# Expert gate weights loaded as whole rows, their last 64 columns placed beside the up columns on chip

### What does this kernel compute?

```python
scores = softmax(xf @ gate_w)
_, sel = top_k(scores + expert_bias, 2)                # two experts per token
order = argsort(sel.reshape(-1), stable=True)
token_idx = order // 2
routed_in = xf[token_idx] * top_scores_sorted[:, None]
h = silu(ragged_dot(routed_in, w1, counts)) * ragged_dot(routed_in, w3, counts)   # w1 gate, w3 up: (8, 512, 448)
routed_out = ragged_dot(h, w2, counts)                 # w2: (8, 448, 512)
out = silu(xf @ sw1) * (xf @ sw3) @ sw2                # the shared expert
out = out.at[token_idx].add(routed_out)
```

### Which lines change?

The gate weights of a chunk come as one transfer of whole rows (448 columns, 1792 bytes) instead of two (64 columns of 256 bytes and 384 columns of 1536). They land 512 columns into a buffer row that is 1024 wide instead of 896. The 64 columns between up and gate are filled on chip: ScalarE copies the last 64 gate columns there as high parts and VectorE subtracts there, each as an instruction of its own ahead of the large one, which now takes twice 448 columns with a gap. The shared expert's weights are treated alike, once. To make room, the buffer `y` lies in `h_sb`, and the first use of it waits until `h_sb` is stored. The products are unchanged.

```diff
-PARTS = [(0, "up", slice(0, HID)), (HID, "gate", slice(MAIN, HID)), (GATE_AT, "gate", slice(0, MAIN))]
+WIDE = 2 * GATE_AT
+PARTS = [(0, "up"), (GATE_AT, "gate")]
+def both_of(w):
+    return w.rearrange("p (a n) -> p a n", a=2)[:, :, 0:HID]
+def tails_of(w):
+    return w[:, HID:GATE_AT], w[:, GATE_AT + MAIN:GATE_AT + HID]
...
-        raw = sb("eraw", [P, KC, 2 * HID])
+        raw = sb("eraw", [P, KC, WIDE])
...
-        y = sb("y", [P, HALVES, DIM])
+        y = h_sb[:, 0:HALVES, :]
...
-                        for at, w, cols in PARTS:
-                            sp.dma_start(raw[:, c, at:at + cols.stop - cols.start],
-                                         w13[w][bass.ds(e, 1), c * P:c * P + P, cols]
+                        for at, w in PARTS:
+                            sp.dma_start(raw[:, c, at:at + HID], w13[w][bass.ds(e, 1), c * P:c * P + P, :]
                                          .rearrange("a p n -> (a p) n")).then_inc(w_in[c], 16)
...
-                    act.wait_ge(w_in[c], 64 * (n + 1))
+                    act.wait_ge(w_in[c], 48 * (n + 1))
...
-                    act.copy(w13_hi[:, i, c], raw[:, c]).then_inc(w_hi_done, 1)
+                    act.copy(tails_of(w13_hi[:, i, c])[0], tails_of(raw[:, c])[1])
+                    act.copy(both_of(w13_hi[:, i, c]), both_of(raw[:, c])).then_inc(w_hi_done, 1)
...
-                    if half == 0 and not is_first(rear):
+                    if half == 0 and is_first(rear):
+                        act.wait_ge(h_stored, 16 * TILES)
+                    elif half == 0:
                         act.wait_ge(y_added, 16 * HALVES * r)
...
-                    dve.tensor_tensor(w13_lo[:, i, c], raw[:, c], w13_hi[:, i, c].bitcast(F32), ALU.subtract)
+                    dve.tensor_tensor(tails_of(w13_lo[:, i, c])[0], tails_of(raw[:, c])[1],
+                                      tails_of(w13_hi[:, i, c])[0].bitcast(F32), ALU.subtract)
+                    dve.tensor_tensor(both_of(w13_lo[:, i, c]), both_of(raw[:, c]),
+                                      both_of(w13_hi[:, i, c]).bitcast(F32), ALU.subtract)
```

More of the change, by code:

```diff
@@ L1130, in route_and_share @@
         spare = sb("spare", [P, SLOTS // P, DIM])
-        raw = sb("sraw", [P, KC, 2 * HID])
+        raw = sb("sraw", [P, KC, WIDE])
         raw2 = sb("sraw2", [P, MC, DIM])
-        w13_hi = sb("sw13_hi", [P, KC, 2 * HID], F32R)
-        w13_lo = sb("sw13_lo", [P, KC, 2 * HID], F32R)
+        w13_hi = sb("sw13_hi", [P, KC, WIDE], F32R)
+        w13_lo = sb("sw13_lo", [P, KC, WIDE], F32R)
         w2_hi = sb("sw2_hi", [P, MC, DIM], F32R)
@@ L1218, in _ @@
             sp.dma_start(bias_row[:], bias.partition_broadcast(P)).then_inc(consts_in, 16)
-            for at, w, cols in PARTS:
-                sp.dma_start(raw[:, :, at:at + cols.stop - cols.start],
-                             {"up": sw3, "gate": sw1}[w][:, cols].rearrange("(c p) n -> p c n", p=P)).then_inc(w_in, 16)
+            for at, w in PARTS:
+                sp.dma_start(raw[:, :, at:at + HID], {"up": sw3, "gate": sw1}[w].rearrange("(c p) n -> p c n", p=P))\
+                    .then_inc(w_in, 16)
             whole = HID // P
@@ L1393, in step @@
                     if i == TPU - 2:
-                        act.wait_ge(w_in, 16 * 5)
+                        act.wait_ge(w_in, 16 * 4)
                     for c in ((0, 1), (2, 3))[i - (TPU - 2)]:
-                        act.copy(w13_hi[:, c, :], raw[:, c, :]).then_inc(w_hi_done, 1)
+                        act.copy(tails_of(w13_hi[:, c, :])[0], tails_of(raw[:, c, :])[1])
+                        act.copy(both_of(w13_hi[:, c, :]), both_of(raw[:, c, :])).then_inc(w_hi_done, 1)
                 if known(u) and u == 1 and i < MC:
@@ L1559, in step @@
                         dve.wait_ge(w_hi_done, c + 1)
-                        dve.tensor_tensor(w13_lo[:, c, :], raw[:, c, :], w13_hi[:, c, :].bitcast(F32), ALU.subtract)\
-                            .then_inc(w_lo_done, 1)
+                        dve.tensor_tensor(tails_of(w13_lo[:, c, :])[0], tails_of(raw[:, c, :])[1],
+                                          tails_of(w13_hi[:, c, :])[0].bitcast(F32), ALU.subtract)
+                        dve.tensor_tensor(both_of(w13_lo[:, c, :]), both_of(raw[:, c, :]),
+                                          both_of(w13_hi[:, c, :]).bitcast(F32), ALU.subtract).then_inc(w_lo_done, 1)
                 if known(u) and u == 1 and i < MC:
@@ L1656, in _, with run_experts @@
                     add(v, j)
-def run_experts(nc, w1, w2, w3, ident, rows, table, expert_of, out, h_stored):
+def run_experts(nc, w1, w2, w3, ident, h_sb, rows, table, expert_of, out, h_stored):
     with ExitStack() as ctx:
@@ L1669, in run_experts @@
         w13 = {"up": w3, "gate": w1}
-        raw = sb("eraw", [P, KC, 2 * HID])
+        raw = sb("eraw", [P, KC, WIDE])
         raw2 = sb("eraw2", [P, MC, DIM])
-        w13_hi = sb("ew13_hi", [P, 2, KC, 2 * HID], F32R)
-        w13_lo = sb("ew13_lo", [P, 2, KC, 2 * HID], F32R)
+        w13_hi = sb("ew13_hi", [P, 2, KC, WIDE], F32R)
+        w13_lo = sb("ew13_lo", [P, 2, KC, WIDE], F32R)
         w2_hi = sb("ew2_hi", [P, 2, MC, DIM], F32R)
@@ L1996, in build @@
                         h_stored)
-        run_experts(nc, w1, w2, w3, ident, rows, table, expert_of, out, h_stored)
+        run_experts(nc, w1, w2, w3, ident, h_sb, rows, table, expert_of, out, h_stored)
 def constants(nc, ident):
```

### What did one profiled run look like?

The page is one execution under the profiler, slowest core; times in us unless marked ns, Lnnn a source line. Parts: engine busy times, 40 slices in busy tenths (PEclk is TensorE's granted clock), DMA queues, the critical chain, the costliest instruction groups (busy, mean ns, idle before and its releaser), DMA issues. The chain is left out here.

```text
span 2049.4 us, 35736 instructions
## 1 busy us (share of the span) xinstructions
PE 1880.5 (92%) x11009; PEld 1629.7 (80%) x11009; DVE 1320.9 (64%) x2677; ACT 1019.9 (50%) x2207; POOL 574.0 (28%) x910
## 2 busy tenths in 40 slices
PE   6998499999999999999999985899969999999997
PEld 4876388887888888888888874888859999999996
DVE  4998366766766767767667664455236666666663
ACT  3544254554554554654555553332126666666663
POOL 2555111111111101111111112120734544555542
PEclk9999699999999999999999995899989999999999
DMA  4343421121121121221211205563657888888883
GB/s 124 125 145 97 155 73 64 44 72 44 64 72 38 70 72 36 72 72 36 72 58 49 72 6 144 174 200 120 130 172 210 224 224 224 224 225 225 223 226 72
DMA packets 145517, 243.17 MB, mean 119 GB/s; under 512 B 43072, under 2 KB 96512, under 8 KB 140352
## 3 DMA queue, kind: packets, MB, share of 16 engines
q1 hardware_dynamic: 125840, 197.86, 31.6%
q0 software_dynamic: 19632, 44.75, 9.9%
HBM read 189.49 MB, written 53.06 MB: 118 GB/s over the span
## 5 line engine op out<-in xcount | busy, mean ns | idle before, releaser
L611 POOL TENSOR_TENSOR rs<-var,aminus_half 128x4 f32<-128x4 f32 (+2 forms) x128 | 129.1, 1009 | 870.2 <-DVE var L913 870.2
L746 PE MATMUL proj_ps<-aw_hi,o_t 128*128 (+3 forms) x768 | 248.4, 405 | 45.2 <-DVE normed L923 45.2
L746 PE MATMUL proj_ps<-aw_hi,hn 128*128 (+2 forms) x768 | 242.9, 398 | 20.3 <-DVE aw_lo L896 16.9
L1888 PE MATMUL egu_ps<-ext_hi,ew_hi 128*128 128x256 f32 x840 | 241.5, 287 | 4.0 <-DVE ext_lo L1951 4.0
L1888 PE MATMUL egu_ps<-ext_hi,ew_lo 128*128 128x256 f32 x840 | 237.8, 283 | 0.0
L1888 PE MATMUL egu_ps<-ext_lo,ew_hi 128*128 128x256 f32 x840 | 236.1, 281 | 0.0
L746 PEld LDWEIGHTS proj_ps<-aw_hi,o_t 128*128 128x128 f32 (+1 forms) x768 | 136.8, 185 | 79.3 <-DVE normed L923 49.0
L746 PE MATMUL kv_ps<-aw_hi,hn 128*92 (+1 forms) x1024 | 192.6, 286 | 5.0 <-DVE aw_lo L896 5.0
L1936 DVE TENSOR_TENSOR ew_lo<-eraw,ew_hi 128x896 fp32r<-128x896 f32 x120 | 130.8, 1090 | 67.0 <-ACT ew_hi L1830 67.0
L1888 PEld LDWEIGHTS egu_ps<-ext_hi,ew_hi 128*128 128x128 f32 x840 | 157.8, 188 | 15.1 <-issue 10.7
L746 PEld LDWEIGHTS proj_ps<-aw_hi,hn 128*128 128x128 f32 (+1 forms) x768 | 133.2, 185 | 43.4 <-issue 21.6
(11 more groups left out here) (220 smaller groups left out, 4714.8 us busy)
## 6 DMA issues: line engine op xcount, KB each, us to landing
hn<-normed_t SPq DMA_DIRECT2D x32, 1472.0 KB, 7.1
eraw<-in_L_ffn_w SPq DMA_DIRECT2D x120, 224.0 KB
eraw<-in_L_ffn_w SPq DMA_DIRECT2D x120, 192.0 KB
eraw<-in_L_ffn_w SPq DMA_DIRECT2D x90, 256.0 KB
sxt<-normed_t SPq DMA_DIRECT2D x8, 1472.0 KB, 8.0
normed_t<-ht POOLq DMA_DIRECT2D x16, 512.0 KB, 4.0
normed_t<-fht SPq DMA_DIRECT2D x16, 512.0 KB, 3.8
xin<-in_x SPq DMA_DIRECT2D x16, 460.0 KB
```

The source lines that it names most:

```text
L611: pool.tensor_tensor(rs[0:R, s, :], var[0:R, s, :], minus_half[0:R, :], ALU.pow)\
L746: mm = pe.matmul(out, lhs, rhs, start=start and n == 0, stop=stop and n == len(pairs) - 1)
L1888: mm = pe.matmul(gu_ps[:, m, k, :], lhs, rhs[:, i, c, :], start=c == 0 and q == 0, stop=c == KC - 1 and q == 2)
```

### How long did it take before?

| | |
|---|---|
| time, median of three | 2049.94 us |
| the profiled execution, its span | 2051.07 us, 2049.4 us |
| TensorE (PE) busy, whole span | 1880.5 us, 92% |
| VectorE (DVE), ScalarE (ACT) busy, whole span | 1320.9 us (64%), 1019.9 us (50%) |
| busy from 1600 to 1800 us | PE 200.00, DVE 137.32, ACT 125.39 us, DMA share 0.86 |
| one block there: gate and up, transposes, down | 10.27 + 0.87 + 5.81 us, one block every 16.95 us |
| ACT's waits for expert weights from DMA (L1823) | 20.5 us, four in all, all before the second block's product |
| PE's one wait at the start of the experts (L1898, for DVE) | 15.4 us |
| packets under 512 bytes, of all packets | 43072 of 145517 |

### Faster or slower?

About level: a run takes 0.42% more time than it did.

The changed kernel takes 2059.04 us (median of five runs, 2056.85 to 2060.11) against 2049.94 us: by the medians 9.1 us or 0.44% slower. The ratio of the means is 1.0042 (8.6 us), its 95% interval 1.0027 to 1.0057. That is above the range of the prediction. All ratios here are of means, all times medians, or single executions where that is said.

A forecast was written before the change was run, and what follows sets the result against it. TensorE was taken to set the pace through the experts, one block every 16.95 us. Waits of 5.8 us less 2 us gained at the starts gave 3.8 us more: 2053.7 us, range 2048.2 to 2057.8.

The forecast's parts named there:

- The wait itself: Transposes in each block: scaling 0.29 us later, TensorE waits about 0.2 us in each of 29 blocks, 5.8 us slower.
- The gain at the starts: First expert's and shared expert's weight loads: fewer packets and issues save together about 2 us, net of added work.
- the 20.5 us that ScalarE waits for expert weights: ScalarE's wait for the first expert's four chunks and the next one's first; the change should save 1 to 2 us there.
- the shared expert's start: Load of the shared expert's weights: up to 1 us sooner, less some 0.3 us of added work.

The follow-up runs named there:

- the shared expert put back: The changed kernel with the shared expert's weights loaded and split as before, routed experts keeping the change: 2056.38 us against 2051.33 us of the kernel before.

### Why was the prediction wrong?

The main cause of the slower time is a wait of TensorE that the two small instructions cause in every block. TensorE's transposes need gathered rows that VectorE has scaled, and VectorE scales them behind the subtractions of chunk 2, which wait for ScalarE's copies. The added 64-column copy (0.13 us) and subtraction (0.14 us) bring the scaling 0.27 us later; 0.06 us had been spare, so the block grew from 16.95 to 17.16 us, 5.6 us from the first product to the last. With the scaling alone moved ahead of those subtractions, and all added work kept, the block took 16.95 us again and the kernel 2051.34 us beside 2051.33 us for the one before.

The prediction forecast this wait, and its number was still 5.3 us too low: 3.8 us of growth where 9.1 were measured. Two things make that up: a gain of 2 us that did not come, and 3.3 us ahead of the first block for which it had no term.

**The wait itself: forecast rightly.** The prediction had a delay of 0.29 us, 0.09 us spare, 0.2 us of wait per block and 5.8 us in all; measured were 0.27, 0.06, 0.21 and 5.6 us. It also held that a part of the delay is free, and that ScalarE's copy and VectorE's subtraction add up on this chain: leaving out either one brought the block to 17.03 or 17.01 us, less than half the wait. The Trainium skill, page "Vector Engine (DVE) Microarchitecture Reference", section 5.2, gives for back-to-back instructions 1.0417 ns per column and about 75 ns each on VectorE, 0.833 ns and about 98 ns on ScalarE (on VectorE measured there from 1024 columns up). For 64 columns an estimate by that page is 0.14 and 0.15 us; the trace agrees with 0.14 and 0.13 us by starts.

**The gain at the starts: the step that failed.** The prediction took off 2 us, since 128 fewer packets and one issue fewer per chunk should bring the first expert's weights, and the shared expert's, sooner. It started from the 20.5 us that ScalarE waits for expert weights, and put the next expert's first chunk among the waits. All four are for the first expert's chunks (15.90, 2.33, 1.27 and 1.02 us), and of the first one 10.69 us had passed when the first of these transfers was issued (idle from 1499.70 us, issue at 1510.39): only 9.8 us could be shortened by faster transfers. Measured: the fourth chunk was there 13.93 us after the first issue instead of 14.22 us, 0.3 us sooner; the first expert's added copies and subtractions used this up, and the first product came 18.65 us after that issue in both kernels. Over all eight traces the fourth chunk took 14.22 and 14.53 us with three transfers for up and gate and 13.92 to 14.23 us with two, and the first product came after 18.65 and 18.96 us and after 18.63 to 18.94 us. At the shared expert's start at most 0.4 us were won (91.58 instead of 91.94 us up to the issue of the load told of below; 91.56 us with the shared expert put back).

A removed packet is worth little: the queue of the loads was busy 31.6% of 2049.4 us before and 31.0% of 2058.4 us after (mean of 16 engines), 647.6 - 638.1 = 9.5 us less, and 9.5 x 16 / 17808 packets is some 8.5 ns each by these two traces. That figure is rough: over all eight traces the queue was busy 641.4 and 647.6 us where the routed experts' weights came in pieces and 633.4 to 645.0 us where they came as whole rows, so it lies anywhere from nothing to some 13 ns. An estimate for the first expert is 4 x 128 packets / 16 engines x 8.5 ns = 0.27 us (0.4 us with 13 ns), close to the 0.29 us measured, which is no more than the traces differ among themselves. Nor did the earlier issue help: the last transfer of the four chunks was issued 6.71 us after the first instead of 7.77 us. What holds the landing was not tested; the bytes, which the change leaves alone, are the likeliest. The Trainium skill, page "DMA: Bandwidth & Descriptors", section Specifications, says that transfers under 512 bytes fall below line rate; the removed pieces of 256 bytes were such, and here that was worth no more than this. With 0 in place of -2 the prediction's sum is about 2055.7 us, inside the range of 2048.2 to 2057.8.

**What the sum did not have: a load near its limit, far from the change.** The 3.3 us ahead of the first block were 1.2 us of a later start of the feed-forward part, in unchanged code, and 2.4 us behind one load of activations that landed after 9.5 us instead of 8.2, less the 0.4 us at the shared expert's start. TensorE waited 0.78 us for that load, and its granted clock was 0.72 for the next five us. The change run again took 6.0 us more than the kernel before, interval of the ratio 1.0021 to 1.0042, where the first comparison had 9.1 us; with the scaling moved ahead and all else kept, the load was on time and nothing of the 3.3 us was left. So neither is a steady part of the cost. The load was late in four of six traces that had the shared expert's change, and on time in the two without. Whether that change favours it stays open: the shared expert's part alone took 1.7 us more than before, with an interval from 0.9997 to 1.0015. Without the shared expert's part the change took 5.0 us more.

**The forecast of the kind of change.** Slower by over 0.2% had a chance of 0.45 and within 0.2% had 0.48; the gain that did not come had moved the sum from clearly slower (5.8 us, 0.28%) to the bound (3.8 us, 0.19%).

### What carries over to other kernels?

An instruction added to a busy-looking but not limiting engine is priced by what stands behind it in that engine's order: find the next product that the limiting engine waits for, and compare the delay with its spare time, which here was 0.06 us in a block of 16.95. Order work that the limiting engine needs ahead of work that is needed a block later; one move of two instructions took the whole cost away. It left no gain either (2051.34 beside 2051.33 us), for the loads had nothing to give: they were hidden behind TensorE's work in the blocks and 0.3 us sooner at the start. Fewer, larger rows of the same bytes are to be valued by the busy time of the queue per packet, not by the share of packets that goes.

### What did the runs show of the hardware that was not expected?

Removing a packet while keeping its bytes saved at most some 13 ns of one DMA engine, about 8.5 ns by the two traces of before and after. A wait of TensorE of 0.78 us cost 2.4 us, since the granted clock fell behind it, to 0.72 over five us (0.50, or 1.2 GHz, for two of them); the other two traces with such a wait show the same (0.83 over ten us with 0.78 us of wait, 0.71 and then 0.95 over five us each with 0.88; 33.44 and 33.54 us to the next load). With a wait of 0.28 us the clock stayed at 1.00 and the same stretch lost 0.4 us (31.43 against 30.96 to 31.00). A wait that recurs every block does not stand in the list of waits of TensorE's products: it was filed as 0.20 us of "issue" before the weight load, and only the length of the block's pieces showed it plainly.
